# First layer: the next block's input is normalised by GpSimd, turned and partly projected right behind the output products

**Profiler page.** One profiled execution on the slowest core, in us unless ns is written; L12 is line 12 of the kernel. 1 busy time (PEld: TensorE's weight loads), 2 busy tenths in 40 slices (PEclk: granted clock), 3 DMA queues, 4 the chain that ended last, 5 costly groups with the idle time before them and its releaser, 6 DMA issues. The chain is left out here.

```text
span 2143.7 us, 34396 instructions
## 1 busy us (share of the span) xinstructions
PE 1932.8 (90%) x12224; PEld 1687.6 (79%) x12224; DVE 1372.3 (64%) x3427; ACT 979.5 (46%) x2000; POOL 701.9 (33%) x687
## 2 busy tenths in 40 slices
PE   6979798982379999999999999999999999999898
PEld 4748485761268988998899889889988988998788
DVE  6576666757666656665665666566566756665666
ACT  3314232421235555555555555555555555554444
POOL 1202020200662243333323432433353143335764
PEclk9989898996599999999999999999999999999999
DMA  7430300203522222124111211511121141111231
GB/s 275 164 118 1 118 1 30 89 20 118 196 101 77 63 82 66 43 69 136 51 47 54 71 43 54 151 53 43 53 77 47 56 141 56 50 44 44 60 111 48
DMA packets 123783, 167.25 MB, mean 78 GB/s; under 512 B 14416, under 2 KB 92512, under 8 KB 123104
## 3 DMA queue, kind: packets, MB, share of 16 engines
q1 hardware_dynamic: 110352, 131.34, 19.6%
q0 software_dynamic: 12448, 33.59, 4.5%
q10 hardware_dynamic: 816, 0.14, 0.1%
HBM read 100.01 MB, written 65.01 MB: 77 GB/s over the span
## 5 line engine op out<-in xcount | busy, mean ns | idle before, releaser
L1854 DVE TENSOR_TENSOR ptl<-score_banks,pth 128x512 fp32r<-128x512 f32 (+3 forms) x432 | 257.9, 622 | 245.1 <-ACT pth L1226 244.5
L1208 ACT ACTIVATE prob<-prob,negmax 128x128 f32<-128x128 f32 (+15 forms) x256 | 307.7, 1202 | 121.9 <-DVE prob L1809 121.6
L942 PE MATMUL bank<-pth,vh 128*128 128x256 f32 x1088 | 314.0, 289 | 22.0 <-DVE ptl L1854 22.0
L942 PE MATMUL bank<-pth,vl 128*128 128x256 f32 x1088 | 308.4, 283 | 0.0
L942 PE MATMUL bank<-ptl,vh 128*128 128x256 f32 x1088 | 308.1, 283 | 0.0
L889 PE MATMUL score_banks<-kh,qh 128*128 128x512 f32 (+3 forms) x640 | 273.2, 427 | 18.8 <-DVE prob L1809 9.8
L1809 DVE TENSOR_SCALAR_CACHE_REDUCE prob<-score_banks,negmax 128x512 f32<-128x512 f32 (+3 forms) x384 | 249.0, 649 | 48.7 <-PE score_banks L891 15.9
L1226 ACT ACTIVATE pth<-score_banks 128x512 fp32r<-128x512 f32 (+3 forms) x432 | 220.9, 543 | 124.7 <-PE score_banks L928 121.0
L1397 POOL DMA_DIRECT2D scratch_slot_y<-ym x128 | 71.0, 555 | 546.3 <-ACT ym L1256 535.6
L1854 DVE TENSOR_TENSOR ptl<-bank,pth 128x512 fp32r<-128x512 f32 (+3 forms) x208 | 119.6, 575 | 184.4 <-ACT pth L1226 184.3
L942 PEld LDWEIGHTS bank<-pth,vh 128*128 128x128 f32 x1088 | 205.8, 189 | 39.0 <-issue 29.4
(11 more groups left out here) (324 smaller groups left out, 3953.8 us busy)
## 6 DMA issues: line engine op xcount, KB each, us to landing
w1T<-in_L_ffn_gate_up_proj SPq DMA_DIRECT2D x128, 192.0 KB, 2.5
scratch_slot_x<-zero SPq DMA_DIRECT2D x64, 256.0 KB, 2.1
xr<-scratch_slot_x SPq DMA_DIRECT2D x128, 128.0 KB, 3.1
scratch_slot_y<-ym POOLq DMA_DIRECT2D x128, 128.0 KB, 2.9
w2T<-in_L_ffn_down_proj SPq DMA_DIRECT2D x128, 96.0 KB, 2.5
scratch_khi<-khi SPq DMA_DIRECT2D x4, 1024.0 KB, 4.3
scratch_klo<-klo SPq DMA_DIRECT2D x4, 1024.0 KB, 7.5
scratch_vhi<-vhi SPq DMA_DIRECT2D x4, 1024.0 KB, 5.9
```

Of the source, the lines that this page charges most:

```text
L942: last = nc.tensor.matmul(ps[OB][:, 0:HPP * P], v[:, b, :], pt[:, b].rearrange("p i q -> p (i q)"), start=(b == 0 and x == 0), stop=(b == ...
L1208: nc.scalar.activation(row, row, ACT.Exp, bias=negmax[:, w % 2:w % 2 + 1], scale=-1.0, accum_out=rowsum[:, t % 4, i:i + 1]).then_inc(p_rea ...
L1854: V.tensor_tensor(ptl[:, at, i, :], turn_bank(w, g)[:, 0:n * P].rearrange("p (b q) -> p b q", q=P), pth[:, at, i, :].bitcast(F32), ALU.sub ...
```

**Timings so far.**

| what | us |
|---|---|
| median of 3 runs | 2152.91 |
| profiled execution | 2145.47 |
| its span | 2143.7 |
| PE busy in the span | 1932.8 (90%) |
| DVE / ACT / POOL busy | 1372.3 / 979.5 / 701.9 |
| 150 to 225 us (rest of a block): PE busy, granted clock | 73.73 of 75.00, 1.00 |
| 223 to 273 us (turn to the next block): PE, DVE busy, granted clock | 35.16, 35.74 of 50.00, 0.79 |

**Task.**

```python
x = L0_attn_u                      # (1, 2048, 256)
xn = _layernorm(x)
s = _L0_attn_ref(xn, ...)          # state space mixer, below
g = _silu(_L0_ffn_ref(xn, ...))    # int weights: qlinear(silu(gate) * up)
x = x + s * g
xn = _layernorm(x)
s = _L1_attn_ref(xn, ...)          # rotary causal attention, 16 heads, 4 key/value heads
g = _silu(_L1_ffn_ref(xn, ...))    # 64 experts, top 4
x = x + s * g

# _L0_attn_ref
zxbcdt = einsum('bld,ed->ble', u, in_proj_w)       # z 512, xBC 640, dt 4
xBC = silu(causal_depthwise_conv(xBC) + conv_b)    # 4 taps
dt = softplus(dt + dt_bias)
y = _ssd(x, dt, A, B, C, D_skip) * sigmoid(z)      # scan over chunks
yn = y / rms(y per head) * norm_w
out = einsum('bld,ed->ble', yn, o_proj_w)
```

**Modification.**

- The next block's input is loaded into `xn` itself, one block ahead. VectorE takes its mean and variance after the first chunk's outputs in the scan, ScalarE its root beside the one of the output norm, and GpSimd normalises it in place.
- TensorE turns it right behind the output products and projects `x0`..`x3` there: sixteen products with the high part first, then eight with the rest. ScalarE copies the turned input out twice (`xnh` and a full copy `xf`), and GpSimd makes the rest `xnl` from these.
- VectorE copies `x0`..`x3` out behind the norm of `x1` and ahead of the keys, and makes `x4`, one convolution, `dt`, and then the other convolutions.
- The stores signal by kind: the convolutions wait for the keys' store, ScalarE's `z` for the keys' and the values'. `acc` and `zs` have changed places in memory, so that `acc` lies over the keys. The jobs are one list over all blocks.

```diff
+        def taken_early(it):
+
+            return [(it, f"xnT{k}", "act" if it else "dve") for k in range(KD)] + [(it, f"x{m}", "dve") for m in range(NH)]
+
+        def block_jobs(it):
+            jobs = [(f"x{NH}", "dve"), ("dt", "dve")]
+            jobs += [(f"z{m}", "act") for m in range(NH)]
+            for m in range(MH):
+                jobs += [(f"gate{m}", "act")] if m < MH - 1 else []
...
+            jobs += [(f"o{c}{j}", "dve") for pair in range(0, NC, 2) for j in range(2) for c in (pair, pair + 1)]
+            rest = [(f"xn1T{k}", "act") for k in range(KD)]
+            rest += [(f"k{h}", "dve") for h in range(KVH)] + [(f"v{c}", "dve") for c in range(NC)] + [("route", "dve")]
+            return [(it, *job) for job in jobs] + (taken_early(it + 1) if it + 1 < NPASS else []) + [(it, *job) for job in rest]
+
+        jobs = Jobs(taken_early(0) + sum(map(block_jobs, range(NPASS)), []))
...
+            def load_next(it):
+                filled(sp, it - 1, f"xnT{KD - 1}")
+                sp.sem_inc(sp_passed, 1)
+                sp.dma_start(xn[:], a["L0_attn_u"][0, it * BLK:(it + 1) * BLK, :].rearrange("(c p) d -> p c d", p=P)).then_inc(next_loaded, 16)
+
+            load_next(1)
...
+                if following + 1 < NPASS:
+                    load_next(following + 1)
                 sp.wait_ge(xn1_ready, (it + 1) * NC)
                 sp.sem_inc(sp_passed, 1)
-                sp.dma_start(scratch["xn1"][bass.ds(it * BLK, BLK), :].rearrange("(c p) d -> p c d", p=P), xn1[:]).then_inc(kv_stored, 16)
...
                 for t, n in ((khi, "khi"), (klo, "klo")):
-                    sp.dma_start(scratch[n][:, :, bass.ds(it * BLK, BLK)].rearrange("h d t -> d h t"), t[:].bitcast(F32)).then_inc(kv_stored, 16)
+                    sp.dma_start(scratch[n][:, :, bass.ds(it * BLK, BLK)].rearrange("h d t -> d h t"), t[:].bitcast(F32)).then_inc(k_stored, 16)
...
                 for t, n in ((vhi, "vhi"), (vlo, "vlo")):
-                    sp.dma_start(scratch[n][bass.ds(it * BLK, BLK), :].rearrange("(c p) d -> p c d", p=P), t[:].bitcast(F32)).then_inc(kv_stored, 16)
+                    sp.dma_start(scratch[n][bass.ds(it * BLK, BLK), :].rearrange("(c p) d -> p c d", p=P), t[:].bitcast(F32)).then_inc(v_stored, 16)
                 if it == NPASS - 1:
                     meet(sp, MEET_L0)
 
-                sp.wait_ge(kv_stored, (it + 1) * 96)
-                sp.sem_inc(pass_stored, 1)
-
...
+            def project_early(it):
+
+                for m in range(NH):
+                    b = begin_at(it, f"x{m}")
+                    cols = slice(DIN + m * P, DIN + (m + 1) * P)
+                    for k in range(KD):
+                        pe.wait_ge(xnh_ready, it * KD + k + 1)
+                        nc.tensor.matmul(b[:, :], winh[:, k, cols], xnh[:, k, :], start=(k == 0), stop=False)
+                        nc.tensor.matmul(b[:, :], winl[:, k, cols], xnh[:, k, :], start=False, stop=False)
+                for m in range(NH):
+                    b = bank(it, f"x{m}")
+                    cols = slice(DIN + m * P, DIN + (m + 1) * P)
+                    for k in range(KD):
+                        if it:
+                            pe.wait_ge(next_rest, (it - 1) * KD + k + 1)
+                        else:
+                            emptied(pe, it, f"xnT{k}")
+                        last = nc.tensor.matmul(b[:, :], winh[:, k, cols], xnl[:, k, :], start=False, stop=(k == KD - 1))
+                    last.then_inc(psum_ready, 1)
+
             pe.wait_ge(first_loaded, 16 * NFIRST)
...
-                emptied(pe, it, f"xnT{KD - 1}")
-                pe.wait_ge(prep_lo, KD)
-
-                for m in range(NCV):
-                    project_input(f"x{m}", winh, winl, slice(DIN + m * P, DIN + (m + 1) * P), P)
+                project_input(f"x{NH}", winh, winl, slice(DIN + NH * P, DIN + (NH + 1) * P), P)
...
+                    turn_input(it + 1)
+                    project_early(it + 1)
...
-                if it + 1 < NPASS:
-                    turn_input(it + 1, lambda name: emptied(pe, it, jobs.last_in_bank(name)))
...
+            def input_kept(it):
+                for k in range(KD):
+                    nc.scalar.activation(xf[:, k, :], bank(it, f"xnT{k}"), ACT.Copy).then_inc(act_evac, 1)
...
-                act.wait_ge(pass_stored, it + 1)
+                if it:
+                    act.wait_ge(k_stored, 32 * it)
+                    act.wait_ge(v_stored, 32 * it)
...
+                    act.wait_ge(next_var, it + 1)
+                    nc.scalar.activation(next_rstd[:], next_mv[:, :, 1], ACT.Sqrt).then_inc(next_root, 1)
...
+                    input_turned(it + 1)
+                    input_kept(it + 1)
...
+                    pool.wait_ge(next_scale, it + 1)
+                    for c in range(NC):
+                        nc.gpsimd.tensor_scalar(xn[:, c, :], xn[:, c, :], next_mv[:, c, 0:1], next_rstd[:, c:c + 1], ALU.subtract, ALU.mult).then_inc(xn_ready, 1)
+                    for k in range(KD):
+                        emptied(pool, it + 1, f"xnT{k}")
+                        nc.gpsimd.tensor_tensor(xnl[:, k, :], xf[:, k, :], xnh[:, k, :].bitcast(F32), ALU.subtract).then_inc(next_rest, 1)
...
+            def next_variance():
+
+                for c in range(NC):
+                    link(V.bn_stats(stats[:, c, :], xn[:, c, :]))
+                linked()
+                for c in range(NC):
+                    link(V.bn_aggr(next_mv[:, c, :], stats[:, c, :]))
+                linked()
+                V.tensor_scalar(next_mv[:, :, 1], next_mv[:, :, 1], LN_EPS, None, ALU.add).then_inc(next_var, 1)
...
-                taps_input(0)
-                taps_input(1)
-
-                dve.wait_ge(pass_stored, it + 1)
-                for m in range(EARLY):
-                    convolve(m)
-                    taps_input(m + 2)
-                for m in range(EARLY + 2, NCV):
-                    taps_input(m)
+                if it == 0:
+                    for m in range(NH):
+                        taps_input(0, m)
+                if it:
+                    dve.wait_ge(k_ready, it * KVH)
+                taps_input(it, NH)
+
+                if it:
+                    dve.wait_ge(k_stored, 32 * it)
+                convolve(0)
...
+                for m in range(1, EARLY):
+                    convolve(m)
+                if it:
+                    dve.wait_ge(v_stored, 32 * it)
...
+                    if c == 0 and it + 1 < NPASS:
+                        dve.wait_ge(next_loaded, (it + 1) * 16)
+                        next_variance()
...
+                    dve.wait_ge(next_root, it + 1)
+                    V.reciprocal(next_rstd[:], next_rstd[:]).then_inc(next_scale, 1)
...
+                    for m in range(NH):
+                        taps_input(it + 1, m)
...
-                    layernorm(xt, xn, (it + 1) * 3 + 1, xn_ready)
...
-                    input_rest(it + 1)
```

More of the change, by code:

```diff
@@ L59, in __init__, with place, rank, before @@
     def __init__(self, jobs):
[L60 to L74, removed]
+        self.names = [(it, n) for it, n, _ in jobs]
+        self.engine = {(it, n): e for it, n, e in jobs}
+        assert len(self.engine) == len(jobs)
+    def place(self, it, name):
+        return self.names.index((it, name)) + 1
+    def rank(self, it, name):
+        at = self.names.index((it, name))
+        return sum(self.engine[n] == self.engine[it, name] for n in self.names[: at + 1])
+    def before(self, it, name):
+        at = self.names.index((it, name))
         return self.names[at - BANKS] if at >= BANKS else None
-    def last_in_bank(self, name):
-        at = self.names.index(name)
-        return self.names[at + (self.total - 1 - at) // BANKS * BANKS]
 def shape_constants():
@@ L190, in build @@
         rstd = sw("rstd", [P, NC])
+        next_mv = sw("next_mv", [P, NC, 2])
+        next_rstd = sw("next_rstd", [P, NC])
         xt = sw("xt", [P, NC, D])
@@ L194, in build @@
         xn1 = sw("xn1", [P, NC, D])
+        xf = mt[:].rearrange("p v h i -> p (v h i)").rearrange("p (k t) -> p k t", t=BLK)
         yt = xn1[:].rearrange("p c d -> p (c d)")[:, 0:NH * P].rearrange("p (h i) -> p h i", h=NH)
@@ L200, in build @@
         early, late = ExitStack(), ExitStack()
+        acc = sb("acc", [P, NCV, BLK], F32, early)
         zs = sb("zs", [P, NH, BLK], F32, early)
-        acc = sb("acc", [P, NCV, BLK], F32, early)
         hT = sb("hT", [P, MH, BLK], F32, early)
@@ L307, in build @@
         gg_ready, act_passed = sem("gg_ready"), sem("act_passed")
-        rope_loaded, pass_stored = sem("rope_loaded"), sem("pass_stored")
+        rope_loaded, next_loaded = sem("rope_loaded"), sem("next_loaded")
+        next_var, next_root, next_scale = sem("next_var_ready"), sem("next_root_ready"), sem("next_scale_ready")
+        turned_kept, next_rest = sem("turned_input_kept"), sem("next_rest_ready")
         k_summed, k_hi = sem("k_summed"), sem("k_hi")
```

(161 more changed lines are left out.)

**After the run.** New time over old: 0.9863, so faster.

The kernel after takes 2121.87 us (median of 4 runs, 2120.22 to 2123.54), the kernel before 2153.3 us on the same chip. The ratio is 0.9863 with a 95% interval of 0.985 to 0.9875, or 29.5 us of 2153.3. The profiled spans are 2143.7 and 2118.4 us, 25.3 us apart; the profiled execution of before was, at 2145.47 us, quicker than its median.

A forecast was written before the change was run, and what follows sets the result against it. A chain through VectorE was taken to set the pace at turns between blocks. Three turns at 11 us less three times 1 us gave 30; 2153 less 30 and a little for the clock gave 2121 us, 8 in 10 between 2107 and 2137.

The forecast's parts named there:

- 2 more for the clock: Whole kernel: beyond the 30 us of summed gains, a little for the clock, giving 2121 us.
- The step priced highest: At each turn, the first convolution runs 8 us behind the keys' store, at 258.5, 9 us before its old start.
- TensorE's waits: At each turn, early products fill the 7.9 us wait almost wholly; later waits of 4.3 and 1.9 us leave the path.
- Keys earlier by 2 us: At each turn, keys stored from about 250 us, 2 us earlier, as TensorE no longer cools in its wait.
- Order of convolutions and copies, 2 us: VectorE's convolutions at each turn: three copies of x1 and later, 2 us, no longer stand between them.
- Variance in the scan, 1 us a block: Scan in three blocks: added variance costs VectorE some 2 us each, half of it on the path.

**Why the prediction was right.**

The forecast was 2121 us, 30 us of gain and 2 more for the clock that no term stands for; 2121.87 us was measured. By the ratio the gain is 29.5 us; between the two profiled executions it is 25.65 us in the first layer. The step priced highest held. The total was closer than its terms, since errors among them cancelled, and that part is luck. A turn below is the stretch from one block of 512 tokens to the next; there are three.

- **Main cause.** The early input and the separate store signal together let VectorE start the convolutions sooner after the keys. In the three turns this start comes 7.95, 8.78 and 7.81 us behind the issue of the keys' store instead of 14.69, 14.79 and 14.65, which is 19.6 of the 25.65 us; about 8 us was forecast. With one signal for all stores put back, the kernel took 2142.57 us, a ratio of 0.9969 instead of 0.9863: 22.8 of the 29.5 us are gone. With the separate signal alone in the kernel before, the ratio was 1.0007, nothing, as VectorE then waits for the convolution's input from TensorE and no longer for the store. So neither half is the cause alone.
- **TensorE's waits.** The kernel before waits 7.9 us for the norm of `x1`, 4.3 for the next input and 1.9 for its rest. The forecast was that the first would nearly go, the other two wholly, and that VectorE's chain and not TensorE would set the gain. The other two are gone, but of the first 3.0 us stay in every turn. TensorE also waits 2.7 and 2.3 us anew in the gate and up products, so VectorE's chain does set the gain. With all stores still under one signal the rest of the change is worth only 6.7 us over three turns, net of the loss by GpSimd below.
- **Keys earlier by 2 us.** This step was too large: 0.14, 1.02 and 0.18 us in the three turns. It assumed that TensorE would not cool in its wait. It still waits 3.0 us, and behind that wait, over the 3 us from 116, 226 and 338 us, the granted clock is 0.50, 0.75 and 0.50 of 2.4 GHz, where 0.50 is the lower level. With GpSimd's subtraction left out the wait is 0.94 us, the clock stays at 1.00 there in all three turns, and the keys' store follows the store of `x1` after 22.3 us instead of the 24.95 of the kernel before, 2.6 us sooner.
- **Order of convolutions and copies, 2 us.** The copies of `x1` and later no longer stand between the convolutions. From the first convolution to the scan's first score it is 1.80, 3.94 and 1.80 us less. The 1.80 us are VectorE's own (first convolution to end of the last takes 20.5 us instead of 22.3), and this step held. The other 2.1 us of the middle turn were missed, and are no property of the change: in the kernel before, the granted clock was 0.59 there over 4 us (1.00 in the same place of the other turns), and VectorE's last up products and first score waited for TensorE. What set the clock down there was not tested.
- **Variance in the scan, 1 us a block.** Mis-sized: it costs nothing that the trace shows. The stretch from the first masked score to the output norm is 0.60 to 0.90 us shorter, although VectorE does the added 2 us there. In the middle turn VectorE waited 3.50 us for TensorE at that point before; now, the variance done, it waits 0.58 us.
- **Not foreseen: GpSimd holds VectorE up.** The rest of the next input is subtracted by GpSimd (2.72 us) just when VectorE multiplies the second pair of heads by the gate. That pair of products takes 2.83 us instead of 0.75, in all three blocks where GpSimd subtracts, and in the last block, where it does not, 0.75. The stretch from the output norm to the store of `x1` is 2.07 us longer in the second and third block and unchanged in the last. With the subtractions left out (the full turned input stands in place of the rest, and all products stay), the pair took 0.75 us and the kernel 2111.04 us, a ratio of 0.9815: they cost 0.48%, or 10.3 us by the ratios and 8.2 by the spans.

The Trainium skill, SBUF — State Buffer, section "SBUF: two separate sides", says that a VectorE operation with two SBUF inputs and a GpSimd operation that reads SBUF want the same pair of ports, and that the one that comes later is blocked for the whole instruction. The trace agrees for the subtraction: the pair, started at 218.14, ends at 220.97, behind GpSimd's end at 220.68. VectorE's additions of heads, which read one input from PSUM, keep their 0.48 us beside GpSimd's normalisation (209.47 to 214.31), and so does the last of the second pair's, which runs beside the start of the subtraction.

Over the three turns the terms come out so:

| term | forecast, us of gain | measured in the profiled executions |
|---|---|---|
| keys earlier | 6 | 1.3 |
| convolutions sooner behind the keys' store | 21 | 19.6 |
| order of convolutions and copies | 6 | 5.4, and 2.1 with the low clock |
| variance in the scan | -3 | 2.1 |
| gating pair beside GpSimd's subtraction | none | -4.1 |
| sum | 30 | 26.4 |

The gain of 29.5 us by the ratio is larger than the profiled executions show; that of the kernel before was 7.8 us below its median of 2153.3.

**What to carry to other kernels.**

When two waits end within a few microseconds of each other, as a store's signal and a late input did here, taking one away gives little; look for what comes second before pricing either. Split a signal by what each waiter's buffer really overlaps, and lay the buffer needed first over the data stored first. When work moves to GpSimd, look at which VectorE operations with two SBUF inputs run beside it: here they, and not GpSimd's own duration, were its price. And read a term off all turns before it is called the change's: one turn of the three before held 4.2 us that the others did not.

**What was not expected of the hardware.**

- GpSimd's two-input subtraction (1.38 us each, 128x512) lengthened a pair of 128x256 VectorE products from 0.75 to 2.83 us. In both kernels the same shows for a group of convolution steps: three steps take 3.65 us (after: 3.64) instead of 2.33 when GpSimd's `mt` products (2.72 us) run beside them.
- GpSimd's normalisation with one tensor input (four of 128x256, 4.84 us, to 214.31) did not: the first pair of the same products ran beside its end, from 213.66, in 0.75 us, and so it did in the turn before (from 103.53, GpSimd's end at 104.20). Spans on GpSimd are rough, so that overlap of some 0.65 us is a weak sign. By the rule of the Trainium skill, SBUF — State Buffer, section "SBUF: two separate sides", this pair would wait too, as the normalisation reads SBUF; these rows speak against that, and no run here settles it.
- TensorE's granted clock fell behind a wait of 3.0 us (0.75 and then 0.68 of 2.4 GHz in the middle turn, 0.50 and then 0.55 to 0.58 in the others, means over 3 us) and stayed at 1.00 behind one of 0.94 us, so that VectorE's 2 us of delay was followed by up to 2.5 us more until the keys' stores.
